# A two-pass graph kernel on one core: x staged at once, row transfers in halves, deeper rings, and 28 loads of the second pass multiplied inside the first

### What does this kernel compute?

```
# x, h: 8192 x 128, adj: 8192 x 8192, W: 128 x 128, all float32
def layer0(x, adj, h):
    return 0.9 * (adj @ x) + 0.1 * h

def layer1(X, A, W, b):
    A_hat = A + eye(n)
    d = A_hat.sum(axis=1) ** (-0.5)
    H = (d[:, None] * A_hat * d[None, :]) @ X
    return H @ W.T + b

x = layernorm(x + layer0(x, adj, h))
x = layernorm(x + layer1(x, adj, W, b))
```

### What was edited?

Eight row blocks of the first pass (8 to 15) host loads of the second pass of row blocks 0 to 7: a string for each row block gives the order of loads multiplied with x and u (D), with x alone (S) and hosted ones (M). Hosted loads have no step that is multiplied directly. They add into the free `acc_u` bank; the sum is added to the stored part of their row block and stored again. The second pass keeps 44 loads, in another order of row blocks. The rings of `a_hi` and `a_lo` go from 4 and 3 to 6 and 5 tiles, the leads from 4, 3, 2 to 6, 5, 4 steps; the issue of a refill stays at step 4k+3 of the load k that used the place. Places: three, a fourth for row blocks 0 to 8 (for loads with x), two more from the end of the first pass on. All of x is staged in the space of u instead of two groups at a time, and W is turned in step 8 instead of before step 0. Row transfers are issued in two halves, by SyncE and ScalarE.

```diff
+HOSTED = {8: "SDSDMDMSMMDS", 9: "SDSDMDMSMMDS", 10: "SDSDMDMMDDS", 11: "SDSDMDMMDDS",
+          12: "SDDDMDMMMDDS", 13: "SDDDMDMMMDDS", 14: "SDDDMDMMDDD", 15: "SDDDMDMMDDD"}
+MIDDLE_GROUPS = {8: (0, 1, 2, 3), 9: (0, 1, 2, 3), 10: (1, 2, 3), 11: (1, 2, 3),
+                 12: (2, 3, 4, 5), 13: (2, 3, 4, 5), 14: (3, 4, 5), 15: (3, 4, 5)}
+SECOND_ROWS = (0, 1, 12, 2, 14, 3, 15, 8, 5, 9, 6, 10, 4, 11, 7, 13)
...
+    loads, first, middle, second, fetches = [], [], [], [], []
+    left = {row: list(range(row // 2, groups)) for row in range(rows)}
+
+    def fetch(load):
+        fetches.append(Fetch(len(loads)))
+        at = len(loads) * steps_a_load
+        job = load.job
+        job.begin = at if job.begin is None else job.begin
+        job.first_u = at if job.first_u is None and load.with_u else job.first_u
+        job.end = at + steps_a_load - 1
+        loads.append(load)
+
...
+        first.append(job)
+        if row not in HOSTED:
+            late = {-(-(i + 1) * groups // known) - 1: i for i in range(known)}
+            alone = iter(range(known, groups))
+            for at in range(groups):
...
+        extra = Job("middle", len(middle), row - 8)
+        middle.append(extra)
         alone = iter(range(known, groups))
...
+        both = iter(range(known) if row < rows - 1 else (1, 2, 3, 4, 0, 5, 6))
+        hosted = iter(MIDDLE_GROUPS[row])
+        for kind in HOSTED[row]:
+            if kind == "M":
+                group = next(hosted)
+                left[extra.row].remove(group)
+                fetch(Load(extra, group, False, True))
+            else:
+                fetch(Load(job, next(both) if kind == "D" else next(alone), True, kind == "D"))
+    for number, row in enumerate(SECOND_ROWS):
+        second.append(Job("second", number, row))
+
+    todo = [(job, left[job.row]) for job in second]
+    todo[:2] = [(job, left[job.row][i:i + 2]) for i in (0, 2) for job in second[:2]]
+    for job, mine in todo:
+        for group in mine:
+            fetch(Load(job, group, False, True))
+    return loads, first, middle, second, fetches
 
...
-    SLOTS = 3
-    HIS, LOS = 4, 3
-    LEAD_T, LEAD_HI, LEAD_LO = 4, 3, 2
+    PLACES = 3
+    HIS, LOS = 6, 5
+    LEAD_T, LEAD_HI, LEAD_LO = 6, 5, 4
...
+    EARLY, LATE, ALL_PLACES = PLACES, PLACES + 1, PLACES + 3
+    EARLY_GROUP, LATE_GROUP, WHOLE_GROUP = 5, 1, 4
+    LAST_X = max(k for k, load in enumerate(LOADS) if load.with_x and LATE_GROUP <= load.group < LATE_GROUP + 4)
+    LATE_FREE = SPL * LAST_X + SPL
+    last_user = {place: -1 for place in range(LATE)}
+    last_user.update({place: LAST_X for place in range(LATE, ALL_PLACES)})
+    uses = [0] * ALL_PLACES
+    issued = -1
+    for f in FETCHES:
+        early = LOADS[f.first].job.kind == "first" and LOADS[f.first].row < 2 * EARLY_GROUP - 1
+        usable = [*range(PLACES), *range(EARLY, LATE * early), *range(LATE, ALL_PLACES * (f.first > LAST_X))]
+        f.user, f.place = min((last_user[place], place) for place in usable)
+        f.use = uses[f.place]
+        uses[f.place] += 1
+        issued = f.issue_at = max(SPL * f.user + SPL - 1 if f.user >= 0 else -1, issued)
+        last_user[f.place] = f.first
+    LAST_EARLY = max(k for k, f in enumerate(FETCHES) if f.place == EARLY)
...
-    SETS2 = 4
+    SETS2, LATE_SETS, FETCH_FIRST = 6, 4, 6
+    LATE_ROW = max(SECOND_ROWS[:LATE_SETS])
+    MIDDLE_FETCH, MIDDLE_ADD, MIDDLE_STORE = 25, 3, 4
...
+        chunk_at = -(-nc.sbuf_base // 32) * 32
+        chunk = sb("chunk", [P, PLACES, RB, QCOLS])
+        PLACE_BYTES = RB * QCOLS * 4
+        place_at = [chunk_at + i * PLACE_BYTES for i in range(PLACES)]
+        place_at += [u_at + EARLY_GROUP * GROUP_BYTES]
+        place_at += [x_at + LATE_GROUP * GROUP_BYTES + i * PLACE_BYTES for i in range(2)]
...
+        x_stage = nc.alloc_sbuf_tensor_at("x_stage", [P, GROUPS, TILES, F], fp32, offset=u_at)
...
-            at = g % 2 * 2
-            return rowbuf[:, at:at + 2, :].rearrange("p s (t f) -> p (s t) f", f=F)
+            return x_stage[:, g, :, :]
+
+        def load_x(eng, g, quadrants):
+            for q in quadrants:
+                eng.dma_start(x_raw(g)[q * Q:(q + 1) * Q, :, :], x_d[g, q]).then_inc(x_loaded[g], 16)
...
+
+        def fetch_middle(eng, mine, m):
+            eng.wait_ge(part_stored, 32 * (HOSTS + m))
+            eng.dma_start(feat[mine], part[MIDDLE[m].row][mine]).then_inc(middle_fetched, 16)
...
+        def row_transfers(eng, mine, t):
+            if t == 22:
+                fetch_rows(eng, mine, 0)
+            for row in first_at(t, STORE_RESID):
+                store_resid(eng, mine, row)
+            for row in first_at(t, STORE_PART):
+                store_part(eng, mine, row)
+            for row in first_at(t, MIDDLE_FETCH):
+                if HOSTS <= row + 1 < BLOCKS:
+                    fetch_middle(eng, mine, row + 1 - HOSTS)
+            for m in middle_at(t, MIDDLE_STORE):
+                store_middle(eng, mine, m)
...
+                for n, f in enumerate(FETCHES[FETCHED_FIRST:]):
+                    if t == f.issue_at:
+                        wait_places(sp, f)
+                        sp.wait_ge(act_issues, n + 1)
+                        load_quadrants(sp, f, SP_QUADRANTS)
+                row_transfers(sp, SP_HALF, t)
...
+            def begin_middle(m):
+
+                pe.wait_ge(part_ready, HOSTS + m)
 
...
+                elif job.kind == "middle":
+                    if s == job.begin:
+                        begin_middle(job.number)
+                    if s % SPL == 0:
+                        pe.wait_ge(ul_ready, 2 * (load.group + 1))
+                    acc.append((acc_u[(HOSTS + job.number + 1) % 2], *u_tiles(load.group), None))
+                    begin.append(s == job.begin)
+                    end.append(s == job.end)
...
 
             def row_work(t):
+                if t == TURN_W:
+                    pe.wait_ge(w_loaded, 16)
+                    nc.tensor.transpose(aux[:, 0:F], w_raw[:, :], ident[:, :]).then_inc(w_turned, 1)
...
+            load_x(act, 0, ACT_QUADRANTS)
+            load_quadrants(act, FETCHES[0], ACT_QUADRANTS)
+            load_x(act, 1, ACT_QUADRANTS)
+            load_quadrants(act, FETCHES[1], ACT_QUADRANTS)
...
+                    nc.scalar.activation(w_t[:, :], aux[:, 0:F], ACT.Copy).then_inc(w_ready, 1)
                 if 0 <= t + LEAD_HI < STEPS and not direct(t + LEAD_HI):
                     make_hi(t + LEAD_HI)
-                for k in range(SLOTS, len(LOADS)):
-                    if t == issue_at[k]:
-                        wait_place(act, k)
+                for f in FETCHES[FETCHED_FIRST:]:
+                    if t == f.issue_at:
+                        wait_places(act, f)
                         act.sem_inc(act_issues, 1)
-                        load_quadrants(act, k, ACT_QUADRANTS)
+                        load_quadrants(act, f, ACT_QUADRANTS)
...
+            def add_middle(m):
+                dve.wait_ge(multiplied, MIDDLE[m].end + 1)
+                dve.wait_ge(middle_fetched, 32 * (m + 1))
+                nc.vector.tensor_tensor(feat, acc_u[(HOSTS + m + 1) % 2][:, :], feat, ALU.add).then_inc(middle_ready, 1)
+
```

More of the change, by code:

```diff
@@ L4, with __init__ @@
 from itertools import accumulate
+class Job:
+    def __init__(self, kind, number, row):
+        self.kind, self.number, self.row = kind, number, row
+        self.begin = self.end = self.first_u = None
 class Load:
-    def __init__(self, row, group, with_x, with_u):
-        self.row, self.group = row, group
+    def __init__(self, job, group, with_x, with_u):
+        self.job, self.row, self.group = job, job.row, group
         self.with_x, self.with_u = with_x, with_u
[L17 to L25, removed]
@@ L28, in plan, with __init__ @@
-def plan(rows, groups, steps_a_load):
-    loads, first, second = [], [], []
+class Fetch:
+    def __init__(self, first):
+        self.first = first
+        self.place = self.user = self.use = self.issue_at = None
+HOSTED = {8: "SDSDMDMSMMDS", 9: "SDSDMDMSMMDS", 10: "SDSDMDMMDDS", 11: "SDSDMDMMDDS",
+          12: "SDDDMDMMMDDS", 13: "SDDDMDMMMDDS", 14: "SDDDMDMMDDD", 15: "SDDDMDMMDDD"}
+MIDDLE_GROUPS = {8: (0, 1, 2, 3), 9: (0, 1, 2, 3), 10: (1, 2, 3), 11: (1, 2, 3),
+                 12: (2, 3, 4, 5), 13: (2, 3, 4, 5), 14: (3, 4, 5), 15: (3, 4, 5)}
@@ L30, in plan @@
     for row in range(rows):
         known = row // 2
-        late = {-(-(i + 1) * groups // known) - 1: i for i in range(known)}
-        alone = iter(range(known, groups))
[L34 to L41, removed]
@@ L42, in plan @@
-    return loads, first, second
+        job = Job("first", row, row)
+        first.append(job)
[3 more added lines that the diff above has]
+            for at in range(groups):
+                fetch(Load(job, late[at] if at in late else next(alone), True, at in late))
+            continue
+        extra = Job("middle", len(middle), row - 8)
+        middle.append(extra)
```

(152 more changed lines are left out.)

93 lines of the change are left out of this document (32 added, 61 removed).

### What does the profiler show before the change?

How to read it: one execution, slowest core, us unless ns; L and a number is a source line. 1 busy time by engine, 2 the same in 40 slices (tenths; PEclk the granted TensorE clock), 3 DMA queues, 4 the chain that set the end, 5 groups by cost and what they waited for, 6 DMA issues and landing times.

```text
span 1674.3 us, 19279 instructions
## 1 busy us (share of the span) xinstructions
PE 1550.0 (93%) x6361; PEld 1146.8 (68%) x6361; DVE 1217.4 (73%) x1393; ACT 836.9 (50%) x1007; POOL 1269.0 (76%) x659
## 2 busy tenths in 40 slices
PE   1798999999999999999999999999998898897887
PEld 1465776777777777888888888887655565565554
DVE  3887787777676676676666655757788789687686
ACT  2464565455455455555545454535354455354454
POOL 3997888788777777677767665768787788686776
PEclk8998999999999999999999999999999999999999
DMA  9999999999999879899777877799999999999995
GB/s 246 282 312 310 316 327 309 296 299 304 260 283 265 251 205 256 227 245 260 216 228 224 246 212 199 224 255 287 307 321 311 313 320 323 292 318 288 284 296 139
DMA packets 466051, 454.40 MB, mean 271 GB/s; under 512 B 15136, under 2 KB 457760, under 8 KB 465952
## 3 DMA queue, kind: packets, MB, share of 16 engines
q1 hardware_dynamic: 254752, 243.44, 53.5%
q10 hardware_dynamic: 211200, 209.74, 43.6%
HBM read 440.53 MB, written 12.58 MB: 271 GB/s over the span
## 4 chain that ended last, share of the span: by engine, by line
PE 63%; DMA 12%; POOL 11%; issue 6%; DVE 3%; ACT 2%; SPq 2%; ACTq 1%; POOLq 0%; DVEq 0%
PE acc_x L537 13%; PE acc_x L530 12%; PE acc_x L531 12%; POOL a_lo L440 10%; DMA chunk<-in_adj_dram 7%; PE acc_x L546 6%; PE acc_u L537 6%; PE acc_u L530 6%; PE acc_u L531 6%; DMA chunk_late<-in_adj_dram 2%; ACT a_hi L666 1%; DVE chunk L793 1%; PE aux L618 1%; ACTq L289 1%; PE acc_u L609 1%
## 5 line engine op out<-in xcount | busy, mean ns | idle before, releaser
L440 POOL TENSOR_TENSOR a_lo<-chunk,a_hi 128x1024 fp32r<-128x1024 f32 x411 | 982.4, 2411 | 307.0 <-PE acc_u L537 151.2
L793 DVE STREAM_TRANSPOSE chunk<-chunk 128x1024 f32<-128x1024 f32 x517 | 616.7, 1216 | 76.3 <-DMA chunk<-in_adj_dram 76.2
L666 ACT ACTIVATE a_hi<-chunk 128x1024 fp32r<-128x1024 f32 x411 | 435.1, 1060 | 441.9 <-DVE chunk L793 204.0
L530 PE MATMUL acc_x<-a_hi,xs 128*128 128x512 f32 x1000 | 423.4, 423 | 4.3 <-ACT a_hi L666 4.2
L798 DVE TENSOR_TENSOR a_lo<-a_ps,a_hi 128x1024 fp32r<-128x1024 f32 x169 | 206.1, 1220 | 292.2 <-PE acc_u L537 176.2
L531 PE MATMUL acc_x<-a_hi,xs 128*128 128x512 f32 x1000 | 392.4, 392 | 0.0
L537 PE MATMUL acc_x<-a_lo,xs 128*128 128x512 f32 x1000 | 361.0, 406 | 30.0 <-POOL a_lo L440 27.2
L666 ACT ACTIVATE a_hi<-a_ps 128x1024 fp32r<-128x1024 f32 x169 | 173.1, 1024 | 155.0 <-PE acc_u L537 69.6
L537 PEld LDWEIGHTS acc_x<-a_lo,xs 128*128 128x128 f32 x1000 | 183.6, 189 | 86.8 <-POOL a_lo L440 45.7
L530 PEld LDWEIGHTS acc_x<-a_hi,xs 128*128 128x128 f32 x1000 | 189.2, 189 | 62.0 <-issue 15.8
L531 PEld LDWEIGHTS acc_x<-a_hi,xs 128*128 128x128 f32 x1000 | 189.1, 189 | 56.0 <-issue 18.0
(11 more groups left out here) (79 smaller groups left out, 1323.6 us busy)
## 6 DMA issues: line engine op xcount, KB each, us to landing
chunk<-in_adj_dram ACTq DMA_DIRECT2D x326, 512.0 KB, 9.0
chunk<-in_adj_dram SPq DMA_DIRECT2D x326, 512.0 KB, 8.8
chunk_late<-in_adj_dram ACTq DMA_DIRECT2D x38, 512.0 KB, 11.1
chunk_late<-in_adj_dram SPq DMA_DIRECT2D x38, 512.0 KB, 11.2
chunk_early<-in_adj_dram ACTq DMA_DIRECT2D x36, 512.0 KB, 8.8
chunk_early<-in_adj_dram SPq DMA_DIRECT2D x36, 512.0 KB, 9.2
rowbuf<-in_x_dram SPq DMA_DIRECT2D x32, 128.0 KB, 6.5
rowbuf<-in_L_gnn_h_dram SPq DMA_DIRECT2D x16, 256.0 KB, 9.1
```

Of the source, the lines that this page charges most:

```text
L440: nc.gpsimd.tensor_tensor(in_bands(lo_tiles(s)), by_tile(a_view(s)), in_bands(hi_tiles(s)).bitcast(fp32), ALU.subtract).then_inc(lo_pool, 1)
L530: nc.tensor.matmul(bank[:, :], high[:, tile + t, :], moving, start=first and t == 0, stop=False)
L666: nc.scalar.activation(in_bands(hi_tiles(s)), source, ACT.Copy).then_inc(hi_ready, 1)
L793: nc.vector.transpose(a_view(s), a_view(s)).then_inc(turned, 1)
```

### How long did it take before?

| | before |
|---|---|
| median of three executions | 1693.76 us (1667.61 to 1696.99) |
| profiled execution, its own time | 1676.13 us |
| its span in the trace | 1674.3 us |
| TensorE busy | 1550.0 us, 93% |
| GpSimd busy | 1269.0 us, 76% |
| VectorE busy | 1217.4 us, 73% |
| ScalarE busy | 836.9 us, 50% |
| moved by DMA | 454.40 MB, mean 271 GB/s |
| mean granted TensorE clock | 0.982 |

### Faster or slower?

New time over old: 1.067, so slower.

The changed kernel takes 1786.73 us (median of four, 1782.78 to 1787.96) against 1684.28 us (1667.61 to 1696.99): the ratio is 1.067, 95% interval 1.062 to 1.071, slower. The profiled execution has a span of 1786.2 us, against 1674.3 us before.

What follows compares the result with a forecast made beforehand. TensorE bounds the middle before the change, transfers the second pass; afterwards one load in flight holds the middle. 475 + 200 + 740 + 303 + 41 + 20 makes 1779 us; predicted 1778, 8 in 10 between 1710 and 1840.

Steps and rivals of the forecast that it cites:

- The loop's price: Row block 9 on, three places: landing 8.3, transpose 1.22, rounding 1.06, handing over 0.2, about 10.8 us a load.
- Row blocks 8 to 15: Blocks 8 and 9 take about 200 us; 10 to 15, with 68 loads, some 63 slowed, about 740 us.
- The first eight row blocks: First pass, row blocks 0 to 7: they end near 475 us.
- The gain from staging x: Start: staging x at once and not waiting for W may give 10 of the 28 us TensorE idled early.
- The second pass: End of the kernel: 44 loads take 303 us, 12.6 MB of rows 41 us, and about 20 at the end.
- take 304 GB/s for a bound of the DMA engines: Second pass: transfers bound it at 304 GB/s, so a 2.1 MB load costs 6.9 us.
- count all 44 loads into this stage: Second pass: it holds 44 loads, taking 303 us.
- The gain hosting should bring: Moving 28 loads takes 193 us from the end, adds 146 us to row blocks 8 to 15: some 45 gained.
- the held issue: Row block 9 on: refill waits for the load before it, one in flight; if not held, kernel ends at 1625 us.

### Why was the prediction right?

The forecast was 1778 us and slower; the kernel took 1787 us, against 1684 before. The main cause of the slowdown is the one it named. Load k is multiplied in steps 4k to 4k+3, and its place is refilled in step 4k+3. With ScalarE's rounding five steps ahead instead of three, this refill stands in ScalarE's program behind the rounding of step 4k+8, the first of load k+2. With three places the refill is load k+3, so it could not be issued before the load in front of it had landed and been transposed, and one load was in flight at a time. Issuing it a single step earlier, in 4k+2, with everything else left as it was, brought the kernel from a span of 1786.2 us to 1642.5, and 142.5 of these 144 us came from row blocks 8 to 15. That a single step out of four is worth all that is the sign of an order in the program and not of a distance. From 840 to 1120 us none of 26 loads was issued before the one in front of it had landed; issued one step earlier, 23 of 31 were. With the new leads and rings alone, put into the kernel before, the time rose to 1740.7 us, and with the old leads put back into the changed kernel it fell to 1619.5. The trace shows the order itself: the issues at 933.34 and 943.81 us followed 0.10 us behind the start of a rounding that had waited 6.64 and 4.83 us. The Trainium skill (DMA: Bandwidth & Descriptors, Anatomy of one DMA — SWDGE (gpsimd) path) says, for DMAs that GpSimd issues, that a semaphore wait takes place on the issuing sequencer before the dispatch. The DMAs here are issued by ScalarE, and the wait is that of the rounding in front of them, of which that section does not speak; that it holds them is what the trace adds.

In spans, the 112 us are made up of three parts, each by a pair of kernels:

| part | row blocks 0 to 7 | 8 to 15 | the rest | sum |
|---|---|---|---|---|
| all but hosting, with the issue in step 4k+2 | +6.1 | +1.4 | -56.6 | -49.1 |
| hosting 28 loads | +0.3 | +186.5 | -169.5 | +17.3 |
| the issue in step 4k+3 | -1.8 | +142.5 | +3.0 | +143.7 |

- **The loop's price.** Forecast: landing 8.3, transpose 1.22, rounding 1.06 and 0.2 for handing over, 10.8 us a load. Measured: a mean gap of 10.8 us. The sum was right with two of its terms off. The rounding is not in the loop, because the issue waits only until the rounding has begun (0.10 us). The way from issue to the start of the transpose is longer, 9.1 us in the turn read here: the forecast took the median landing of single quadrants, but all four must land, and the last of them, issued 0.4 us behind the first, landed 9.06 us after the first issue. The two errors nearly cancel. As an estimate, the 2.1 MB of a load at the 343 GB/s reached elsewhere are 6.1 us, so 3.0 us of the 9.1 do not go with the bytes, that 0.4 among them. The Trainium skill (SBUF — State Buffer, The DMA setup-cost knee) states a roughly fixed part of about 2 us for every transfer; the 3.0 us here lie somewhat above it.
- **Row blocks 8 to 15.** Forecast: about 940 us (200 for 8 and 9, 740 for the rest). Measured: 946.3 (213 and 733).
- **The first eight row blocks.** Forecast: they end near 475 us, 10 us sooner than before. Measured: 526.8, and before they had ended at 522.2. The forecast gave no row for the end of this stage and put it some 40 us too early in the kernel before already. The gain from staging x did not come either. The first load landed sooner, at 13.0 us instead of 16.5, but ScalarE had all its issues of x in its program before its first rounding of x, and the last eight of them took 11.3 us. So that rounding began at 30.3 us instead of 18.6, the first load was multiplied at 33.9 us instead of 25.1, and the first row block ended at 108.6 us instead of 102.1. With the old leads that start was as late, 34.0 us, but the row block ended at 103.4 and the stage at 517.7, so most of the loss that is left at the end of the stage belongs to the leads.
- **The second pass.** Forecast: 364 us, for 44 loads and 12.6 MB of rows, together 105 MB, at the 304 GB/s of before, and 20 us at the end. Measured: 313 us. Two steps failed. One was to take 304 GB/s for a bound of the DMA engines, whose share was 1.11: the changed kernel moved 334 GB/s until its last load had landed, which saved 28 us. And a kernel with nothing hosted and the refill issued one step earlier moved 343 at a share of 1.09, with its row transfers in halves over two queues and a fifth place. Taking that place away cost 21 us; sending all halves through SyncE's queue cost 80. The other step was to count all 44 loads into this stage: only 39 were issued in it, as the places were refilled ahead, and 95 MB were moved instead of 105, some 32 us less at 304 GB/s. The work behind the last load took 28 us instead of 20.
- These two errors, 52 us too little at the start and 51 too much at the end, cancel by luck. The total is nearer than its parts deserved.
- **The gain hosting should bring.** Forecast: 28 loads at 6.9 us less, 28 at 5.2 us more, 45 us to the good, and 1625 us for the kernel without the held issue. Measured with the refill issued one step earlier: 1645 us, and 1630 us with no load hosted at all. With these leads hosting loses some 15 us. A load costs 6.7 us in the middle, not 5.2: of the 186.5 us for 28 loads, 149 are their 672 matmuls at the 0.221 us of the kernel with nothing hosted, 23 are more idle time of TensorE (24.1 us instead of 1.0), and 15 are matmuls that were slower in the mean. And a load saves 6.1 us at the end, not 6.9, since the second pass had become faster by itself. With the leads of before the changed kernel took 1619 us, and TensorE idled only 4.4 us in its middle; whether hosting pays there was not run.
- **The leads do harm elsewhere too.** With the leads of before put back the middle took 27 us less than with the refill issued one step earlier (one execution), 20 of them idle time of TensorE. Of this, 15.6 us are seen as TensorE's wait for ScalarE to copy a row block's sums, which also stands behind the rounding five steps ahead (15.8 against 0.2 us). The remainder was not isolated.

### What carries over to other kernels?

An engine's program is one line: when a lead is lengthened, look up what now stands in front of every DMA issue on that engine, and count the loads that can still be in flight. If the issue of a refill stands behind work on the load just before it, the stage runs at one landing plus its handling per load, whatever rate the other stages reach. The same holds at the start: DMAs that are needed late should not stand in front of work that is needed first. And a full share of the DMA engines at fewer GB/s than another stretch reaches is no proof of a bandwidth bound: look at whether one queue carries more than the other before pricing a load by it.

### What did the runs show of the hardware?

- The DMA engines' share does not tell a rate. In the second pass the kernel before moved 304 GB/s at a share of 1.11, the kernel with all row transfers on one queue 290 at 1.11 (1200 to 1680 us), and the same kernel with them on two queues 343 at 1.09.
- The queue that issues matters. Moving half of the row transfers from SyncE to ScalarE shortened the kernel by 87 us (1717.0, one execution, to 1629.8). The Trainium skill (DMA: Bandwidth & Descriptors, Issuing engines are not separate DMA queues) says that issuing from several engines saves only the sequencer's time, which is usually small. That time was not small here: with all row transfers on SyncE an issue took 2.1 us there in the mean (170 from 1200 to 1600 us), and SyncE was issuing for 352 of 400 us; on ScalarE, with loads alone, an issue took 0.55 us. Why an issue takes longer on the fuller queue no run shows.
- A DMA issue on ScalarE's queue leaves as soon as the instruction in front of it has begun, not when it has ended: 0.10 us after its start, with 1.06 us to run. From 640 to 1100 us of the changed kernel, 39 of 43 load issues followed a start by less than 0.15 us.
